# Two layers of self- and cross-attention with experts on eight cores: the norm of x is ended and transposed ahead of the context's statistics

**Profiler page.** How to read it: one execution, slowest core, us unless ns; L and a number is a source line. 1 busy time by engine, 2 the same in 40 slices (tenths; PEclk the granted TensorE clock), 3 DMA queues, 4 the chain that set the end, 5 groups by cost and what they waited for, 6 DMA issues and landing times. The chain is left out here.

```text
span 254.7 us, 4848 instructions; the slowest of 8 cores (250.2 to 254.7 us)
## 1 busy us (share of the span) xinstructions
PE 226.4 (89%) x1784; PEld 183.3 (72%) x1784; DVE 153.7 (60%) x497; ACT 124.2 (49%) x247; POOL 44.7 (18%) x67
## 2 busy tenths in 40 slices
PE   5688898999999997798999999999968988787991
PEld 5576345766676755465999999999757768666991
DVE  4428998998866397585461162764498613535225
ACT  3069001657778836438734554852106842325740
POOL 2099586710000031001000100000000151001000
PEclk9979655999999999979899999999999999999998
DMA  7923865500000003000030033460100000000000
GB/s 156 272 67 82 177 227 165 176 3 1 3 0 3 0 3 106 0 0 3 0 107 1 3 127 122 151 178 32 53 1 3 0 3 0 0 3 1 4 0 10
DMA packets 7391, 14.28 MB, mean 56 GB/s; under 512 B 883, under 2 KB 1736, under 8 KB 7368
## 3 DMA queue, kind: packets, MB, share of 16 engines
q1 hardware_dynamic: 7368, 13.97, 19.3%
HBM read 12.86 MB, written 0.07 MB: 51 GB/s over the span
## 5 line engine op out<-in xcount | busy, mean ns | idle before, releaser
L539 ACT ACTIVATE P<-ps_sc 128x1024 f32<-128x1024 f32 (+2 forms) x46 | 43.6, 986 | 35.8 <-PE ps_sc L735 35.5
L985 DVE TENSOR_REDUCE m_raw<-ps_ring 128x1 f32<-128x512 f32 (+1 forms) x96 | 51.8, 594 | 5.6 <-PE ps_ring L666 2.8
L549 ACT ACTIVATE P<-ps_sc,cols 128x256 f32<-128x256 f32 (+1 forms) x96 | 33.6, 450 | 28.2 <-PE ps_sc L837 23.7
L850 PE MATMUL ps_ring<-w,P 128*128 128x128 f32 x320 | 38.1, 275 | 0.0
L850 PEld LDWEIGHTS ps_ring<-w,P 128*128 128x128 f32 x320 | 36.9, 192 | 0.2
L666 PE MATMUL ps_ring<-k_m,q 128*128 128x512 f32 x64 | 29.1, 550 | 1.8 <-DVE q L942 1.3
L1119 DVE SCALAR_TENSOR_TENSOR x<-ps_ring,comb,x 128x128 f32<-128x128 f32 x39 | 12.2, 347 | 27.5 <-PE ps_ring L850 26.4
L496 ACT ACTIVATE hi_part<-ps_ring,cols 128x256 fp32r<-128x256 f32 (+2 forms) x40 | 17.9, 518 | 17.2 <-PE ps_ring L626 8.4
L666 PEld LDWEIGHTS ps_ring<-k_m,q 128*128 128x128 f32 x64 | 13.5, 228 | 12.1 <-DVE m_raw L985 7.3
L765 PE MATMUL ps_of<-P,v_aug 128*32 128x256 f32 (+1 forms) x384 | 21.5, 349 | 0.2 <-ACT P L539 0.2
L735 PEld LDWEIGHTS ps_sc<-q,k_m 128*128 128x128 f32 x128 | 18.7, 196 | 3.9 <-ACT P L539 1.3
(11 more groups left out here) (158 smaller groups left out, 359.9 us busy)
## 6 DMA issues: line engine op xcount, KB each, us to landing
w<-in_w SPq DMA_DIRECT2D x24, 256.0 KB, 3.2
watt<-in_watt SPq DMA_DIRECT2D x4, 512.0 KB, 5.3
w_raw<-in_w SPq DMA_DIRECT2D x8, 256.0 KB, 3.4
k_m<-k_st SPq DMA_DIRECT2D x8, 128.0 KB, 2.4
rows<-in_rows SPq DMA_DIRECT2D x1, 896.0 KB, 8.6
watt<-in_watt SPq DMA_DIRECT2D x4, 128.0 KB, 5.3
w_raw<-in_mask SPq DMA_DIRECT2D x2, 256.0 KB, 8.9
x<-in_x SPq DMA_DIRECT2D x1, 256.0 KB, 3.3
```

What stands on the lines that cost most here:

```text
L539: act.activation(P[t % PRING][0:p, :, 0:w], ps_sc[t % 2][0:p, :, 0:w], ACT.Exp, scale=float(HD) ** -0.5, **hidden_keys).then_inc(wide_done, 1)
L549: ins = act.activation(dst, src, ACT.Gelu, bias=col(COL_B1 + (L * E + e) * NC + c))
L850: ins = pe.matmul(bank[:, i * 128:(i + 1) * 128], hidden(P[t % PRING], L, c)[:, i * 128:(i + 1) * 128], w, start=c == 0, stop=c == NC - 1)
L985: dve.tensor_reduce(m_raw[i % 2][:, t, g, j:j + 1], bank[:, 0:S if a == 0 else S // HALVES], AX.X, ALU.max).then_inc(bank_done, 1)
```

**Starting point.**

| what | value |
|---|---|
| time, median of 3 runs | 256.94 us (256.59 to 259.06) |
| the profiled execution, its own time | 256.46 us |
| its span (first to last instruction), slowest core | 254.7 us (the 8 cores: 250.2 to 254.7) |
| PE busy | 226.4 us (89%) |
| DVE busy | 153.7 us (60%) |
| ACT busy | 124.2 us (49%) |
| POOL busy | 44.7 us (18%) |
| mean granted TensorE clock, core 4 | 0.943 |
| x issued at 0.72 us, to landing | 3.3 us |
| watt[0], queries and keys (L344), issued at | 1.62 us |
| ctx_x issued at | 2.10 us |
| zero fills of k_m on POOL (L408) | 4 in 7.05 us, from 12.23 us |
| first scores of "max" (L666) on PE | 25.84 us |

**Reference program.**

```python
# B=2 sequences, 512 tokens, D=128; context: 77 tokens; 16 heads; 8 experts, top 2
def _ln(x, g, b):
    m = x.mean(-1, keepdims=True)
    v = ((x - m) ** 2).mean(-1, keepdims=True)
    return (x - m) / jnp.sqrt(v + EPS) * g + b
# layer 0
q = _ln(latents, sa_ln_g, sa_ln_b)                 # latents: x,   "norm sa"
x = latents + _mha(q, q, sa_in_w, sa_in_b, sa_out_w, sa_out_b)
qc = _ln(x, ca_q_ln_g, ca_q_ln_b)
kv = _ln(tokens, ca_kv_ln_g, ca_kv_ln_b)           # tokens: context, "norm ctx"
x = x + _mha(qc, kv, ca_in_w, ca_in_b, ca_out_w, ca_out_b)
x = _fuse_moe(x, ...)
# layer 1
x = _layernorm(x + _attn(x, x, x, ..., causal=True), ln1_g, ln1_b)
x = _layernorm(x + _attn(x, encoder_output, encoder_output, ..., False), ln2_g, ln2_b)
x = _layernorm(x + _moe(x, ...), ln3_g, ln3_b)
```

**Patch.** In ORDER the steps normc and turn of x (sa) come directly behind its normb, ahead of the three steps of the context's norm. GpSimd's zero fills of k_m wait for normc of sa, not for normc of ctx. In the root without ScalarE (normb of caq, moe and ln3), the single-tile case, which is ln3 alone, computes y·v·y by another instruction.

```diff
 ORDER = """
-    resid 0 0; resid 0 1; norma sa; normb sa; norma ctx; normb ctx; normc sa; turn sa; normc ctx; kproj 0 1 0;
+    resid 0 0; resid 0 1; norma sa; normb sa; normc sa; turn sa; norma ctx; normb ctx; normc ctx; kproj 0 1 0;
     turn ctx; kproj 0 0 0; qproj 0 1 0; kproj 0 1 1; maskr; qproj 0 0 0; ckproj 0; vproj 0; kproj 0 0 1; qproj 0 0 1;
...
             pool.memset(vc_aug[0][:, :, :], 0.0)
-            pool.wait_ge(xhat_ready, ORD["normc", "ctx"] + 1)
+            pool.wait_ge(xhat_ready, ORD["normc", "sa"] + 1)
             for gp in (1, 0):
                 for g in range(2):
                     pool.memset(k_m[:, 2 * gp + g, :, :].bitcast(f32), 0.0).then_inc(zeros_ready[gp], 1)
...
                     for _ in range(NEWTON):
                         if nt == 1:
-                            link(dve.tensor_scalar(sq, y, y, v, ALU.mult, ALU.mult))
+                            link(dve.scalar_tensor_tensor(sq, y, v, y, ALU.mult, ALU.mult))
```

**Effect.** Slower: a run takes 1.0% more time than it did.

The changed kernel took 260.45 us (median of 13 runs) where the kernel before took 257.73 us beside it: a ratio of 1.0101, 95% interval 1.0072 to 1.013. It is slower by 1%, where 1.1% faster was forecast. The profiled execution took 259.66 us and its slowest core, now core 6, has a span of 257.9 us.

The account below looks back on a forecast made before the run. At the start every engine waits for one chain, from x's norm to the first scores. 2.3 us from its shift, 0.2 at ln3 and about 0.3 for the clock make 2.8: 256.94 becomes 254.1 us, range 252.6 to 255.9.

Parts of the forecast that it names:

- The transposes were to move by 2.34 us: Start, TensorE: x's transposes move from 11.98 us to the warm-up's end at 9.64; first projection from 13.60 to about 11.25.
- VectorE's few small operations beside the fills: Start, VectorE: its few small operations beside GpSimd's fills should not suffer; no time was counted for them.
- The context's norm was to end at about 11.1 us: Start, VectorE: the context's norm ends at about 11.1 us, before TensorE asks for its transpose; its load lands at 9.18.
- The fills' earlier end: Start, GpSimd: fills of 7.05 us end near 15 instead of 19.3 us; nobody waited for them, so no gain.
- The clock: Projections, TensorE's granted clock, 0.64 in 13.5 to 16 us: up to 0.5 us gain or loss, about 0.3 gain counted.
- ln3 was to save 0.2 us: Program's end: three operations of ln3's root go from 273 to about 210 ns each, 0.2 us in all.
- The way to a slower kernel that was named: Scores and units, behind the shifted start, run at the lower clock level some us longer: 260 us; slower given 0.05.

**Why the prediction was wrong.**

The prediction, 254.1 us, was that norm and projections of x move 2.3 us forward, that the fills beside VectorE's work give and take nothing, and that 0.2 us goes at the end. It came out at a ratio of 1.0101, slower. The main cause: GpSimd's zero fills (of k_m, then of v_aug), now running from 7.5 to 16.3 us, held up the context's scaling, a tensor_scalar of 77x128 elements from SBUF to SBUF, which took 3.8 to 4.9 us instead of 0.34 us on five of eight cores. With that one instruction written as a scalar_tensor_tensor, and all else as in the changed kernel, the time was 254.34 us, a ratio of 0.9874 to the kernel before; so the collision cost 2.3% (1.0101 over 0.9874 is 1.023), which is 5.9 us, and turned a gain of 3.2 us into a loss. With the fills alone put back behind the context's norm, and the new order kept, the scaling took 0.34 us on all eight cores.

The 5.9 us have two parts. TensorE stood 3.56 us at the context's transpose on the slowest core. Behind that wait the projections ran at a granted clock of 0.50: from this transpose to the first scores that core took 12.5 us, against 9.7 to 9.8 us on the three cores that escaped, at a granted clock of 1.00, and on all eight with the other form.

Point by point:

- The transposes were to move by 2.34 us, and the first projection to about 11.25 us. Right in kind, 0.5 us short in size. On the slowest cores they stood at 10.19 and 11.75 us, from 11.98 and 13.60. The warm-up held them, as said, but kept TensorE busy to about 10.2 us there and not to 9.64.
- VectorE's few small operations beside the fills were to suffer nothing. This is the step that failed. It went by how few and how small they are, and not by their form. The context's statistics and its one-column operations ran beside fills in the times they always take (0.29 and 0.15 to 0.22 us), a tensor_scalar of one column among them. So did the splits, the parts of the projections that VectorE writes (0.88 us for two), where nothing held stood ahead of them. The scaling did not, and on the five late cores the first two splits, behind it in VectorE's order, ended only when it did. The Trainium skill, page "SBUF — State Buffer", section "Who interferes with whom", states the rule: VectorE and GpSimd share one pair of SBUF ports, tensor_scalar can take a mode that needs it, and then whichever comes second "fully blocks"; an instruction with two SBUF inputs contends only with GpSimd work that reads SBUF, and a fill only writes. The two forms measured here, 3.8 to 4.9 us and 0.35 us beside the same fills, agree; that the mode was in use is not shown by any run. The same section gives the pair to whoever issues first, for the whole instruction. The measurements depart from that in two ways: on five cores the scaling stayed blocked past the ends of two fills, and with only the fills moved its record began 0.14 us ahead of the fill's and it was the one that waited. (Whether the start of a record is the moment of issue is not shown.) The old wait of the fills for the context's norm was what kept the two apart, and the change removed it.
- The context's norm was to end at about 11.1 us, before TensorE asks for it. This failed too. The steps share one order on all engines, so the context's logarithm stood behind the eviction of hT on ScalarE: its statistics ended at 9.5 us, the logarithm began at 11.50 and the scaling could start at 12.57 (on the slowest core). By itself that costs little: with the scaling in its other form it ended at 12.0 us, and TensorE stood there at 12.06. But it put the scaling further into the fills.
- The fills' earlier end was to give nothing, as nobody waited for them. Wrong for the combination. With the new order and late fills the kernel took 256.56 us, ratio 0.9958: VectorE waited 3.1 us, when it came to write the values, for rows, a tile that GpSimd prepares behind the fills. Before the change six of the eight cores already waited 0.6 us there; the slowest core, which the forecast was read from, did not. The new order, early fills and an instruction that isn't blocked by them together give 0.9874. That the forecast's 2.8 us is close to these 3.2 us is in part luck: only about 1.1 us of them came without the early fills, which the sum put at nothing.
- The clock was to give up to 0.5 us or take as much, with 0.3 us of gain in the sum. It took more. The slowest core's first scores came 3.11 us later (28.95 against 25.84). Of that, 1.54 us is the context's transpose (16.41 against 14.87) and 1.57 us lies behind it. There the granted clock was 0.50 from 16 to 22 us, where it had been 0.73 and then 1.00 before; four matmuls of a projection took 1.91 us, against 1.43 us before and 1.03 us on cores at a granted clock of 1.00. In the kernel with late fills and in the one with the other form, where TensorE had no such wait, the granted clock stayed at 1.00 from 10 to 22 us on all cores.
- ln3 was to save 0.2 us: its three operations went from 0.27 to 0.22 us each, 0.15 us in all.
- The way to a slower kernel that was named, 260 us by a lower clock in the scores and the units behind them, has the measured time and not what happened. From the first scores to the end the slowest core took about 229 us before and after; the loss lies ahead of them. That the number fits is luck.

The metric takes the slowest of eight cores. Three cores of the changed kernel escaped with a short wait (0.53 to 1.58 us for the scaling) and had spans of 250.2 to 252.5 us; they counted for nothing.

Moving the fills alone, in the old order, left the time the same (0.9986, interval 0.9962 to 1.001), although the scaling took 2.05 us there on every core: it ended before TensorE came to it (14.27 against 15.24 us on the slowest core). The loss thus needs both halves of the change. With the changed kernel's context logarithm put ahead of the eviction of hT, so that the scaling starts 1 to 3 us earlier, ten runs fell into two heaps: five of 253.8 to 254.4 us and five of 258.1 to 259.1 us.

Not settled: why the scaling came in behind some fills and not behind others. In the profiled executions of the kernels with only the fills moved and with the logarithm first, where it began to wait during the first or second fill, it got in at the end of one of these two on all 16 cores. In the changed kernel, where it began to wait during the third, three of eight cores got in at that fill's end and five did not, none of those five at the next end, and all five at the end of v_aug's fill.

**What to carry to other kernels.**

A wait that looks too strict may keep two engines off one resource; before relaxing it, list every instruction of the other engine that will now run beside the freed one, and look at its form and not only at its size: here a tensor_scalar of 77x128 elements was held and one of a single column was not. For the scaling here a form that the fills don't hold cost nothing extra (scalar_tensor_tensor, 0.35 against 0.34 us). When a chain moves forward, look also at what was just in time for it: here GpSimd's rows, which became the next limit once the norm was early.

**What the runs showed of the hardware beyond what was expected.**

- A blocked instruction can stay blocked over several others. Back-to-back fills of 1.80 us each held a 0.34 us tensor_scalar for up to 4.88 us, past the ends of two fills. The cost can be that of the whole row of fills, and not of one of them.
- The start in VectorE's record is not the moment at which the instruction has its way: with only the fills moved, the scaling's record began 0.14 us before the fill's on all eight cores, and still it took 2.05 us.
- With the context's logarithm first, the times of one kernel fell into two heaps (254 and 258.5 us, nothing between), with only one or two of eight cores late in each run of the upper heap. A race of this kind on single cores is the likely reason; no run of the upper heap has a trace.
